# Linear attention: key-value sums folded into the output weights, feature map of the next chunk ahead of the high part of the queries

## What was changed

The output weights stay plain f32. Before the chunks, each of the 16 `kv` blocks is transposed (TensorE, ScalarE), multiplied by its 128 rows of the output weights, and split into the high and low parts of `fold`. The chunks then need no numerator: the spread reciprocals multiply the query features, and the projection uses `fold`. The feature map is exp(-relu(-q)) on ScalarE, two operations, and max-add on VectorE. The denominators of pair p go to rows 32 (p mod 4) and on, so that they fill 128 rows with four groups, and run together after the chunk's last query. The reciprocal is split into two 128-row operands, two matmuls per pair. TensorE takes the spread matmuls of chunk n and the queries of chunk n+1 in turn, pair by pair; ScalarE takes the next chunk's feature map ahead of `high`. The loops over chunks are written out. In the diff, removed lines and empty ones are left out.

```diff
@@ -1523,7 +1523,7 @@
                                                        kvacc[g][rows, 0:np_, rows])
                             for p in range(3 * g, 3 * g + np_):
...
+                                op2 = nc.vector.tensor_copy(ks[rows, bass.ds(b * PAIRS + p, 1), 2 * (p // 4) + h:2 * (p // 4) + h + 1],
                                                             kvacc[g][rows, p % 3:p % 3 + 1, P:P + 1])
                         op.then_inc(kv_read, 1)
                         op2.then_inc(kv_read, 1)
@@ -1535,196 +1535,260 @@
     with ExitStack() as ctx:
         m = Names(nc, ctx, "la")
         pair = lambda n, s: (m.sb(n + "_hi", s, F32R), m.sb(n + "_lo", s, F32R))
...
+        wq = pair("wq", [P, EK2, INNER])
+        load_split(nc, "law", [(t["wq1"].rearrange("(k p) n -> p k n", p=P), *wq)])
+        fold = pair("fold", [P, B * PAIRS, E])
+        wo = m.sb("wo", [P, PAIRS, E])
         bo = m.sb("bo", [P, EK2])
...
+        ident = m.sb("ident", [P, P])
+        spread_in = m.sb("spread_in", [P, PAIRS, P])
+        spread = m.sb("spread", [P, PAIRS, P], F32R)
         xs = pair("xs", [P, EK2, CH])
...
+        kvt = [m.sb(f"kvt{i}", [P, P]) for i in range(2)]
+        neg, eq, of = ([m.sb(f"{n}{i}", [P, CH]) for i in range(2)] for n in ("neg", "eq", "of"))
+        qf = [m.sb(f"qf{i}", [P, PAIRS, CH]) for i in range(2)]
+        dn, rd = m.sb("dn", [P, CH]), m.sb("rd", [P, CH])
+        rs = pair("rs", [P, CH])
         os_ = pair("os", [P, PAIRS, CH])
         qacc = [m.ps(f"qacc{i}", [P, CH]) for i in range(2)]
...
+        inv = [m.ps(f"inv{i}", [P, CH]) for i in range(2)]
+        den = m.ps("den", [P, CH])
         out = m.ps("out", [P, EK2, CH])
...
+        ready, b_in, xh, xl, q_mm, neg_rdy, eq_rdy, qf_rdy = (
+            m.sem(n) for n in ("ready", "b_in", "xh", "xl", "q_mm", "neg", "eq", "qf"))
+        turned, kvt_rdy, fold_mm, fold_h, fold_l = (m.sem(n) for n in ("turned", "kvt", "fold_mm", "fold_h", "fold_l"))
+        den_mm, dn_rdy, rd_rdy, rh_rdy, rl_rdy, inv_mm, of_rdy, oh, ol, out_mm, x_rdy = (
+            m.sem(n) for n in ("den_mm", "dn", "rd", "rh", "rl", "inv_mm", "of", "oh", "ol", "out_mm", "x"))
+        NF = B * PAIRS
         m.sem.start()
         with nc.Block() as block:
             @block.sync
             def _(sp):
+                sp.dma_start(spread_in[:], t["spread"]).then_inc(b_in, 16)
                 sp.dma_start(bo[:], t["bout"]).then_inc(b_in, 16)
...
+                sp.dma_start(ident[:], t["ident"]).then_inc(b_in, 16)
+                sp.dma_start(wo[:], t["wout"].rearrange("(k p) n -> p k n", p=P)).then_inc(b_in, 16)
             @block.tensor
             def _(pe):
...
+                def query(n, p):
+                    if p == 0:
+                        pe.wait_ge(xl, n + 1 + ONE)
+                    if n or p >= 2:
+                        pe.wait_ge(qf_rdy, n * PAIRS + p - 1 + ONE)
+                    for k in range(EK2):
+                        mm = product3(nc, qacc[p % 2][:], [w[:, k, p * P:(p + 1) * P] for w in wq],
+                                      [a[:, k, :] for a in xs], k == 0, k == 1)
+                    mm.then_inc(q_mm, 1)
+                def denominators(n):
+                    pe.wait_ge(dn_rdy, n + ONE)
                     for p in range(PAIRS):
...
+                        if p % 4 == 0:
+                            pe.wait_ge(qf_rdy, n * PAIRS + p + 4 + ONE)
+                        g = p % 4 * DQ
+                        mm = nc.tensor.matmul(den[g:g + DQ, :], ks[:, n // CPB * PAIRS + p, :], qf[n % 2][:, p, :],
+                                              start=(p < 4), stop=(p >= 4), skip_group_check=True)
+                    mm.then_inc(den_mm, 1)
+                def turn(i):
+                    if i >= 2:
+                        pe.wait_ge(kvt_rdy, i - 1 + ONE)
+                    nc.tensor.transpose(inv[i % 2][:, 0:P], kv[:, i, :], ident[:]).then_inc(turned, 1)
+                def fold_in(i):
+                    pe.wait_ge(kvt_rdy, i + 1 + ONE)
+                    if i >= 2:
+                        pe.wait_ge(fold_l, i - 1 + ONE)
+                    nc.tensor.matmul(out[:, i % 2, 0:E], kvt[i % 2][:], wo[:, i % PAIRS, :], start=True,
+                                     stop=True).then_inc(fold_mm, 1)
+                def inverse(n, p):
+                    g = n * PAIRS + p
+                    if p == 0:
+                        pe.wait_ge(rl_rdy, n + 1 + ONE)
+                    if g == 0:
+                        pe.wait_ge(kvt_rdy, NF + ONE)
+                    if g >= 2:
+                        pe.wait_ge(of_rdy, g - 1 + ONE)
+                    nc.tensor.matmul(inv[g % 2][:], spread[:, p, :], rs[1][:], start=True, stop=False)
+                    nc.tensor.matmul(inv[g % 2][:], spread[:, p, :], rs[0][:], start=False, stop=True).then_inc(inv_mm, 1)
                 def project(n):
...
+                    if n:
+                        pe.wait_ge(x_rdy, n + ONE)
+                    else:
+                        pe.wait_ge(fold_l, NF + ONE)
                     for p in range(PAIRS):
                         pe.wait_ge(ol, n * PAIRS + p + 1 + ONE)
                         for e in range(EK2):
...
+                            mm = product3(nc, out[:, e, :], [w[:, n // CPB * PAIRS + p, e * P:(e + 1) * P] for w in fold],
                                           [a[:, p, :] for a in os_], p == 0, p == PAIRS - 1)
                     mm.then_inc(out_mm, 1)
...
+                for p in range(PAIRS):
+                    query(0, p)
+                denominators(0)
+                pe.wait_ge(b_in, 64 + ONE)
+                turn(0)
+                for i in range(NF):
+                    if i + 1 < NF:
+                        turn(i + 1)
+                    fold_in(i)
+                pe.wait_ge(ready, 1 + ONE)
+                for n in range(NCH):
+                    for p in range(PAIRS):
+                        inverse(n, p)
+                        if n + 1 < NCH:
+                            query(n + 1, p)
+                    if n + 1 < NCH:
+                        denominators(n + 1)
+                    project(n)
             @block.scalar
             def _(act):
...
+                def x_high(n):
                     act.wait_ge(q_mm, n * PAIRS + ONE)
...
+                    nc.scalar.activation(xs[0][:], x[:, :, n * CH:(n + 1) * CH], ACT.Copy).then_inc(xh, 1)
+                def feature(n, p):
+                    g = n * PAIRS + p
+                    act.wait_ge(q_mm, g + 1 + ONE)
+                    if g >= 2:
+                        act.wait_ge(eq_rdy, g - 1 + ONE)
+                        act.wait_ge(qf_rdy, g - 1 + ONE)
+                    nc.scalar.activation(neg[p % 2][:], qacc[p % 2][:], ACT.Relu, scale=-1.0).then_inc(neg_rdy, 1)
+                    act.wait_ge(neg_rdy, g + 1 + ONE)
+                    nc.scalar.activation(eq[p % 2][:], neg[p % 2][:], ACT.Exp, scale=-1.0).then_inc(eq_rdy, 1)
+                def turned_out(i):
+                    act.wait_ge(turned, i + 1 + ONE)
+                    if i >= 2:
+                        act.wait_ge(fold_mm, i - 1 + ONE)
+                    nc.scalar.activation(kvt[i % 2][:], inv[i % 2][:, 0:P], ACT.Copy).then_inc(kvt_rdy, 1)
+                def fold_high(i):
+                    act.wait_ge(fold_mm, i + 1 + ONE)
+                    nc.scalar.activation(fold[0][:, i, :], out[:, i % 2, 0:E], ACT.Copy).then_inc(fold_h, 1)
+                def inverse_high(n):
+                    act.wait_ge(rd_rdy, n + 1 + ONE)
+                    act.wait_ge(inv_mm, n * PAIRS + ONE)
+                    nc.scalar.activation(rs[0][:], rd[:], ACT.Copy).then_inc(rh_rdy, 1)
+                def high(n, p):
+                    act.wait_ge(of_rdy, n * PAIRS + p + 1 + ONE)
+                    act.wait_ge(out_mm, n + ONE)
+                    nc.scalar.activation(os_[0][:, p, :], of[p % 2][:], ACT.Copy).then_inc(oh, 1)
+                x_high(0)
+                for p in range(PAIRS):
+                    feature(0, p)
+                x_high(1)
+                act.wait_ge(b_in, 64 + ONE)
+                nc.scalar.activation(spread[:], spread_in[:], ACT.Copy).then_inc(ready, 1)
+                turned_out(0)
+                for i in range(NF):
+                    if i + 1 < NF:
+                        turned_out(i + 1)
+                    fold_high(i)
+                inverse_high(0)
+                for n in range(NCH):
                     for p in range(PAIRS):
...
+                        if n + 1 < NCH:
+                            feature(n + 1, p)
+                        high(n, p)
+                    if n + 2 < NCH:
+                        x_high(n + 2)
+                    if n + 1 < NCH:
+                        inverse_high(n + 1)
             @block.vector
             def _(dve):
...
+                def x_low(n):
                     dve.wait_ge(xh, n + 1 + ONE)
...
```

(109 more changed lines are left out.)

32 lines of the change are left out of this document (removed).

## What the kernel has to compute

```python
def elu_feature_map(t):
    return jnp.where(t > 0, t + 1.0, jnp.exp(t))
qkv = x @ Wqkv                       # x: (2, 2048, 256), Wqkv: (256, 3 * 1024)
q, k, v = jnp.split(qkv, 3, axis=-1) # each into 16 heads of 64
q = elu_feature_map(q)
k = elu_feature_map(k)
kv = jnp.einsum('bhnd,bhnf->bhdf', k, v)
k_sum = k.sum(axis=-2)
qkv_out = jnp.einsum('bhnd,bhdf->bhnf', q, kv)
q_k_sum = jnp.einsum('bhnd,bhd->bhn', q, k_sum)
out = qkv_out / (q_k_sum[..., None] + EPS)
return out @ Wout + bout
```

## Baseline

| what | value |
|---|---|
| median of 3 runs | 4319.97 us (4319.6 to 4321.68) |
| profiled execution, and its span | 4309.1 us, 4307.0 us |
| mean granted TensorE clock | 0.914 |
| linear attention, loads of its weights to the last add | 3097.8 to 3526.5 us |
| busy in 3097 to 3527 us: TensorE, VectorE, ScalarE | 367.5, 218.5, 128.1 us |
| busy in one chunk, 3302 to 3352 us: TensorE, VectorE, ScalarE | 44.9, 26.7, 15.3 us, granted clock 0.97 |
| first denominators done, start of the first spread matmul | 3142.2 us, 3147.7 us |
| ScalarE on 128 x 512: exp, high part of the heads' result | 597 ns, 623 ns |
| reciprocal on VectorE, 16 x 512 | 3341 ns |
| a table load of ScalarE | 1283 ns |

### One profiled run, no edit

One profiled execution on the slowest core, in us unless ns is written; L12 is line 12 of the kernel. 1 busy time (PEld: TensorE's weight loads), 2 busy tenths in 40 slices (PEclk: granted clock), 3 DMA queues, 4 the chain that ended last, 5 costly groups with the idle time before them and its releaser, 6 DMA issues. The chain is left out here.

```text
span 4307.0 us, 90998 instructions
## 1 busy us (share of the span) xinstructions
PE 3640.3 (85%) x30396; PEld 2257.3 (52%) x30396; DVE 2757.9 (64%) x5240; ACT 2069.7 (48%) x3009; POOL 826.1 (19%) x497
## 2 busy tenths in 40 slices
PE   7699999999999999999936599869789984699990
PEld 4244444444444444444413488557644443599990
DVE  6578787888878787888826444532255555457773
ACT  6266666666666666666602222222233232346661
POOL 0522222222222222222200000000000000423335
PEclk9599999999999999999967699989889995899995
DMA  6411111111111111111151111000000001336654
GB/s 220 125 45 39 35 29 39 32 39 33 33 39 38 31 32 36 36 40 27 38 145 35 56 29 29 0 20 0 22 0 0 0 0 48 134 106 229 232 201 122
DMA packets 188626, 257.86 MB, mean 60 GB/s; under 512 B 72169, under 2 KB 147785, under 8 KB 182409
## 3 DMA queue, kind: packets, MB, share of 16 engines
q1 hardware_dynamic: 170781, 173.84, 13.8%
q0 software_dynamic: 17376, 78.13, 5.2%
HBM read 196.40 MB, written 68.29 MB: 61 GB/s over the span
## 5 line engine op out<-in xcount | busy, mean ns | idle before, releaser
L842 DVE TENSOR_TENSOR att_kmax<-att_kmax,ring 128x512 f32<-128x512 f32 x1980 | 1300.3, 682 | 192.8 <-PE ring L504 180.0
L714 ACT ACTIVATE att_prob<-score 128x1024 f32<-128x1024 f32 x1024 | 1037.4, 1023 | 578.5 <-DVE score L870 358.4
L504 PE MATMUL ring<-att_q,att_k 96*128 96x512 bf16 (+3 forms) x2508 | 773.0, 359 | 45.7 <-DVE att_kmax L842 26.3
L504 PE MATMUL score<-att_q,att_k 128*128 128x512 bf16 (+3 forms) x2434 | 628.4, 353 | 45.4 <-issue 29.1
L602 PE MATMUL oacc<-att_prob,att_v 128*32 128x256 f32 (+1 forms) x8704 | 558.0, 376 | 0.0
L504 PEld LDWEIGHTS ring<-att_q,att_k 96*128 96x128 bf16 x2508 | 234.4, 98 | 468.5 <-DVE att_kmax L842 236.8
L602 PEld LDWEIGHTS oacc<-att_prob,att_v 128*32 128x32 f32 x8704 | 266.6, 109 | 272.7 <-issue 171.7
L767 POOL PARTITION_ALL_REDUCE att_allmax<-att_kmax x66 | 214.2, 3245 | 986.9 <-DVE att_kmax L842 981.1
L1921 POOL DMA_INDIRECT slots<-moe_xtok,places x64 | 64.2, 1003 | 1564.0 <-ACT moe_xtok L2108 1544.8
L504 PEld LDWEIGHTS score<-att_q,att_k 128*128 128x128 bf16 x2434 | 218.0, 101 | 211.8 <-ACT att_prob L714 47.7
L824 DVE TENSOR_TENSOR ring<-ring,att_band 128x147 f32<-128x147 f32 (+2 forms) x726 | 206.7, 285 | 148.4 <-PE ring L504 118.3
(11 more groups left out here) (265 smaller groups left out, 6486.8 us busy)
## 6 DMA issues: line engine op xcount, KB each, us to landing
att_qband<-q_parts SPq DMA_DIRECT2D x216, 64.0 KB, 2.2
att_q<-q_parts SPq DMA_DIRECT2D x216, 64.0 KB, 2.2
att_k<-k_late SPq DMA_DIRECT2D x216, 64.0 KB, 2.2
att_k<-k_early SPq DMA_DIRECT2D x216, 64.0 KB, 2.2
slots<-in_blank SPq DMA_DIRECT2D x1, 9984.0 KB, 33.4
moe_xg<-slots SPq DMA_DIRECT2D x39, 256.0 KB, 2.9
results<-moe_y SPq DMA_DIRECT2D x39, 256.0 KB, 2.2
ffn_wb<-router_rows SPq DMA_DIRECT2D x64, 128.0 KB, 3.3
```

Of the source, the lines that this page charges most:

```text
L504: mm = nc.tensor.matmul(out[:, c - a:d - a], k[early][u][0:rows, kt * P:(kt + 1) * P], q[u][0:rows, c:d], start=True, stop=True)
L714: nc.scalar.activation(prob[f % NPROB][:], score[f % 2][:], ACT.Exp, scale=0.25).then_inc(exp_done, 1)
L842: nc.vector.tensor_tensor(here, here, acc[:], ALU.max).then_inc(again_read, 1)
```

## Timing with the edit

Run time went down by 3.3%.

The changed kernel takes 4177.25 us (median of 4 runs, 4174.01 to 4178.93) against 4320.83 us of before (4319.6 to 4322.68): a ratio of 0.9667, 95% interval 0.9651 to 0.9682. The profiled execution took 4175.81 us, its span is 4173.8 us, its mean granted clock 0.917.

A forecast was written before the change was run, and what follows sets the result against it. TensorE was taken to bound the linear attention before, VectorE the new pair loop. 119 us saved over seven chunks, less 6 us net and 3 us friction, gave 110 us less, 4210 us; predicted 4212 us, within 4188 to 4245 us.

The forecast's parts named there:

- A pair is paced by VectorE, three operations, 2.06 us: Chunk's pair loop: VectorE needs 0.691 + 0.691 + 0.682 = 2.06 us per pair, against TensorE's 1.87 us.
- Denominators in four column groups, 1 to 3.5 us: Behind each chunk's pairs: eight denominator matmuls in four column groups take 1 to 3.5 us; one alone about 0.87 us.
- 31 to 34 us per chunk, 33 with friction: Linear attention chunk: pairs, fill, denominators and projection total 31 to 34 us, 33 with friction; 17 us less, seven times.
- the fill: Start of a chunk's pair loop: about 2 us to fill, on top of 8 x 2.06 us on VectorE.
- The period of before was read from one chunk, 50.0 us: Linear attention before the change: one chunk of 512 tokens takes 50.0 us, TensorE busy for 44.9 us of it.
- 16 folds at 1 us, 16 us, and 3 us of friction in the first chunk: Added cost: 16 transposes and folds chained through ScalarE and VectorE, about 1 us each; 3 us friction in first chunk.
- 10 us saved ahead of it: Ahead of the folds: no output-weight split, wait for constants or denominators between queries; saves about 10 us.
- The reciprocal chain hides under the projection: End of each chunk: the reciprocal chain, 6 us, hides under the projection of 48 x 0.23 = 11.2 us.
- If Relu and Exp needed tables of their own, 4335 us: ScalarE rival, held unlikely: two 1.283 us loads per pair, 4.4 us per pair, period 50 us, kernel 4335 us.
- the 9 us lost elsewhere: Outside the steady chunks: net 6 us lost between folds and savings, and 3 us of friction in the first chunk.

## Review

### Why the prediction was right in its mechanism and wrong in its size

The main cause of the 143.6 us is the chunk of the linear attention, which fell from 50.45 to 30.20 us, seven times, 141.5 us. In it the numerators are gone, TensorE takes this chunk's heads and the next chunk's queries pair by pair instead of one loop after the other, the denominators run side by side behind them, and a wait of 4.5 us for the split input is gone. What was gained and lost outside the chunks nearly cancels.

- **"A pair is paced by VectorE, three operations, 2.06 us": right.** Measured 1.99 us in the later pairs of a chunk; the first four go at TensorE's pace. Neighbours on VectorE overlap by some 0.08 us, and 0.10 us is lost ahead of each divide, which waits for the low part that frees its buffer. TensorE's 1.86 us lie just under it. With the two plain f32 numerator passes of each pair put back as work that nothing reads, TensorE needed 2.73 us per pair and set the pace: 36.3 us per chunk, 4221.8 us.
- **"Denominators in four column groups, 1 to 3.5 us": too wide, and this was the largest doubt.** They run side by side: four matmuls of two passes take 1.0 us, and the other four fell into the wait for the last feature map, so only 1.0 us stood on the path. With all eight in one group, the spread matrix kept at 128 rows, they took 7.0 us, the chunk 33.8 us and the kernel 4204 us. The low end, 1 us, could have been chosen: in the page of the kernel before, another matmul with 32 output columns (the attention's, 8704 times) lasts 376 ns and is busy for 64 ns.
- **"31 to 34 us per chunk, 33 with friction": the step that failed.** The terms add up to 30.7 to 33.2 us; of the 33 us, 29.7 us were the pairs, the fill and the projection, and 3.3 us were left for the denominators and for friction. The chunk took 30.2 us: 17.9 us until the last feature map was done (forecast 18.5 us), 1.0 us of denominators behind it, 11.3 us for the projection (forecast 11.2 us), and no friction. So the denominators and friction were put 2.3 us too high and the pairs 0.6 us. 2.8 us too much, seven times, are 20 us.
- **The period of before was read from one chunk, 50.0 us: a small miss.** The chunks differ, and the mean is 50.45 us; 3 us in all.
- **"16 folds at 1 us, 16 us, and 3 us of friction in the first chunk": too much, by 6.7 us.** The stretch that holds the fold grew by 12.3 us (0.87 us per block), and the first chunk showed no friction. With the other terms as forecast, a chunk of 30.2 us would have given 4190 us, just inside the range; it took this miss and the small ones to bring the time below it.
- **"10 us saved ahead of it": right,** 11.2 us. **"The reciprocal chain hides under the projection": right;** TensorE goes from the last pass of the projection to the first spread matmul without a gap.
- **"If Relu and Exp needed tables of their own, 4335 us": did not happen.** The working of that figure also does not close: an unchanged period and the 9 us lost elsewhere give 4329 us. No table load stands in the linear attention of the trace. The Trainium skill, page ScalarE: Activation LUTs, section Table sets: the hidden batching unit, says that cheap functions such as relu are in every set, and the trace agrees.
- **Unexplained:** the stages behind the linear attention took 3.4 us less in these two executions. That was not looked into.

What the chunk's 20.2 us hang on was tested from the changed kernel's side. With heads and queries in separate loops again the chunk took 39.3 us (4241 us), so the interleave is worth 9.1 us per chunk as long as the fold is there. Some of it is clock: in separate loops TensorE's granted clock was 0.91 over a chunk, and 1.00 in the changed kernel. The numerator passes are worth 6.1 us with the interleave and 0.1 us without it (39.4 us, 4242 us). The column groups are worth 3.6 us. These do not add up to a sum, since each depends on the others.

With separate loops and numerator passes the chunk was still 11 us shorter than before. One chunk of each trace, 10.7 us apart, shows where, on TensorE. The wait for the split of the next chunk's input, 4.5 us, is gone. The queries took 19.2 us before and 14.4 us now: the denominators of six pairs stood between them before, so that a query came every 2.56 us, and behind the 4.5 us wait the granted clock was 0.50, so that the first six passes took 1.3 us longer. The heads took 12.2 us before and 10.6 us now, though the numerators were the same; a pair took 1.5 us with its one spread pass of 64 rows, and 1.32 us with two of 128 rows. Denominators and projection at the end are alike. This is read from the traces; none of it was tried alone.

The order on ScalarE is what lets the interleave pay. With the high part of the result ahead of the next chunk's feature map, each pair became a closed chain through both engines, 3.93 us instead of 1.99 us, and the kernel took 4287 us: three quarters of the gain gone, with no instruction added.

### What to carry to other kernels

Price a software-pipelined loop twice: by the busiest engine, and by the longest chain that the fixed order on each engine closes, with every operation in it that stands in between on the same engine; the better of two orders was worth 110 us here. A removed matmul pays only where TensorE is within reach of the pace: the same passes cost 6.1 us per chunk in the interleaved order and 0.1 us in the other, where they also filled gaps behind which the clock had fallen. When each term of a forecast has a row under it, let the low ends stand as the low end of the range, and add no friction that no row shows.

### What the runs showed of the hardware

- Matmuls with 32 output columns that go to different groups of 32 rows of the accumulator run side by side: four f32 matmuls of 512 columns take 1.0 us, and 3.5 us when they share one group.
- A matmul with 32 instead of 128 rows of weights among full-height ones was slower, not faster: passes started 0.32 to 0.34 us apart at its borders, between two such matmuls, and between the first two full-height passes behind them, instead of 0.23 us. A pair took 2.25 us instead of 1.99 us, and the kernel 18 us more. Zero rows up to 128 brought that back. The Trainium skill, page TensorEngine Tiling (Array Packing), section Key Properties, says that changing the tiling mode drains TensorE. The gaps at the borders agree; the gaps between passes of equal height stay unexplained, as they were not tested further.
- Plain f32 passes between fp32r passes of full size cost no switch: 2.73 us for eight fp32r passes at 0.23 us and one f32 matmul of 0.87 us, which is also what one takes among its like (eight in one group, 7.0 us).
- TensorE's granted clock fell behind idle time, so that a wait cost more than its own length: after one of 4.5 us in the kernel before it was 0.50 (1.2 GHz), and fp32r passes started 0.43 us apart instead of 0.23 us. With separate loops, where TensorE waited up to 1.2 us ahead of five of the eight spread matmuls, it was 0.51 for 6.1 us. In the changed kernel, whose longest wait in a chunk is 1.32 us, it stayed at 1.00.
